# Output stores held behind the next step's W operand, and 80 accumulated output tiles in place of 96, in a layer of scan attention and a quantized feed-forward block

**Profile.** The page is one execution under the profiler, slowest core; times in us unless marked ns, Lnnn a source line. Parts: engine busy times, 40 slices in busy tenths (PEclk is TensorE's granted clock), DMA queues, the critical chain, the costliest instruction groups (busy, mean ns, idle before and its releaser), DMA issues.

```text
span 2881.6 us, 35315 instructions; the slowest of 8 cores (2853.3 to 2881.6 us)
## 1 busy us (share of the span) xinstructions
PE 2764.3 (96%) x12976; PEld 1257.3 (44%) x12976; DVE 1470.1 (51%) x1603; ACT 696.2 (24%) x810; POOL 189.0 (7%) x301
## 2 busy tenths in 40 slices
PE   5999999999999999999999999999999979899968
PEld 3544444444444444444444444444444434344423
DVE  3332456655555555555555555522144654664744
ACT  3343233333333333333333333200000000000000
POOL 1000000000000000000000000000000101001211
PEclk9999999999999999999999999999999989999989
DMA  9742156677777655555555645499926669349683
GB/s 198 195 153 84 56 109 168 161 159 170 177 169 147 169 156 139 144 143 151 134 142 145 161 131 145 130 292 282 320 94 234 154 153 246 149 139 269 159 201 50
DMA packets 207336, 473.78 MB, mean 164 GB/s; under 512 B 16928, under 2 KB 119616, under 8 KB 181184
## 3 DMA queue, kind: packets, MB, share of 16 engines
q1 hardware_dynamic: 129936, 247.50, 28.3%
q0 software_dynamic: 42768, 142.76, 21.6%
q10 hardware_dynamic: 34464, 81.28, 12.8%
HBM read 280.47 MB, written 170.17 MB: 156 GB/s over the span
## 4 chain that ended last, share of the span: by engine, by line
PE 89%; DMA 7%; DVE 2%; issue 1%; ACT 1%; another core or an unknown queue 0%; ACTq 0%; SPq 0%; DVEq 0%; POOL 0%; POOLq 0%
PE ps L374 53%; PE ps L457 19%; PE ps L310 8%; PE ps L405 8%; DMA Wb<-t_scr 3%; DMA y_out<-ot 2%; DMA xp_scr<-xpr 1%; PE ps L296 1%; DVE Wb L912 1%; DMA a_s<-dt_scr 1%; PE ps L285 0%; DVE stat L678 0%; DMA xb<-x_full 0%; ACT xn L480 0%
## 5 line engine op out<-in xcount | busy, mean ns | idle before, releaser
L457 PE MATMUL ps<-Wb,Fs 128*128 128x512 f16 x3136 | 691.4, 384 | 71.3 <-DVE vA L995 55.0
L457 PEld LDWEIGHTS ps<-Wb,Fs 128*128 128x128 f16 x3136 | 309.4, 99 | 453.3 <-issue 92.5
L374 PE MATMUL ps<-X,wop 128*128 128x512 f16 x2048 | 452.6, 379 | 0.4 <-ACT sD L570 0.4
L374 PE MATMUL ps<-X,wr 128*128 128x512 f16 x2048 | 452.7, 379 | 0.0
L374 PE MATMUL ps<-T,wop 128*128 128x512 f16 x2048 | 452.5, 379 | 0.0
L374 PEld LDWEIGHTS ps<-X,wop 128*128 128x128 f16 x2048 | 200.3, 98 | 242.3 <-issue 0.9
L374 PEld LDWEIGHTS ps<-T,wop 128*128 128x128 f16 x2048 | 200.3, 98 | 241.6 <-issue 0.2
L374 PEld LDWEIGHTS ps<-X,wr 128*128 128x128 f16 x2048 | 200.2, 98 | 241.8 <-issue 0.7
L310 PE MATMUL ps<-X,win 128*128 128x512 f16 x1024 | 233.9, 382 | 1.3 <-ACT X L486 1.3
L374 PE MATMUL ps<-T,wr 128*128 128x512 f16 x1024 | 231.5, 379 | 0.0
L405 PE MATMUL ps<-wo,ysT 128*128 128x512 bf16 x1024 | 221.2, 379 | 0.0
(11 more groups left out here) (102 smaller groups left out, 2095.1 us busy)
## 6 DMA issues: line engine op xcount, KB each, us to landing
wr<-wgu POOLq DMA_DIRECT2D x64, 1024.0 KB, 10.2
Fs<-f_scr SPq DMA_DIRECT2D x56, 1024.0 KB, 19.6
t_scr<-wt SPq DMA_DIRECT2D x64, 512.0 KB, 7.3
f_scr<-FB SPq DMA_DIRECT2D x64, 512.0 KB, 5.3
Wb<-t_scr SPq DMA_DIRECT2D x32, 1024.0 KB, 19.1
f_scr<-SO SPq DMA_DIRECT2D x48, 512.0 KB, 4.0
Wb<-wd POOLq DMA_DIRECT2D x24, 1024.0 KB, 11.8
y_out<-ot POOLq DMA_DIRECT2D x96, 256.0 KB, 16.3
```

The source lines that it names most:

```text
L374: inst = TE.matmul(bank(2 * pb + h), lhs[:, kt, :], rhs[:, kt, h * 512:(h + 1) * 512], start=bool(first) and kt == 0, stop=(kt == 7), skip ...
L457: inst = TE.matmul(bank(base + t), F[:, kt, t * P:(t + 1) * P], W[:, kt, :], start=fresh and kt == 0, stop=(kt == 15), skip_group_check=no ...
```

**Timings so far.**

- time, median of 3: 2885.73 us (2885.48 to 2888.56)
- the profiled execution: its time, span of its slowest core: 2883.79 us, 2881.6 us
- spans of the 8 cores: 2853.3 to 2881.6 us
- busy share of TensorE, VectorE, ScalarE, GpSimd: 96%, 51%, 24%, 7%
- chain that ended last, whole span: TensorE 89%, DMA 7%, VectorE 2%
- matmuls of the down product (L457): 3136, 691.4 us busy, 71.3 us idle before them
- one 128 x 512 float32 add on VectorE (L895): 692 ns
- accumulating stores of `y_out`: 96 of 256 KB, median 16.3 us to landing
- W blocks from `t_scr`, by halves: 32 of 1024 KB, median 19.1 us to landing

**Reference program.**

```python
xn = layernorm(x)                                  # x: 4 x 4096 x 2048, float32
xp = einsum('btd,ed->bte', xn, W_in)
dt = softplus(einsum('btd,hd->bth', xp, W_dt) + b_dt)
a  = exp(dt[..., None] * -exp(log_A))              # 32 heads of 64
ys = scan over t of  s[t] = a[t] * s[t-1] + xp[t]  # associative scan
attn = einsum('bte,de->btd', ys, W_out)
fuse = silu((xn @ w_gate) * s_gate) * ((xn @ w_up) * s_up)   # int8 weights, 8192 wide
ffn  = (fuse @ w_down) * s_down                    # 8192 -> 2048, int8 weights
return x + attn + ffn
```

**Modification.** The eight stores of a step's last two output blocks (`j` = 2 and 3) wait in GpSimd's program until the next step's last W block (role 3) has landed; step 6, which has no next step, doesn't wait. Step 5 no longer stores its product to two places: it stores one sum, and copies the product into `acc`, whose old content that sum has just used; step 6 then adds its product to `acc` and stores the sum. So 80 tiles are stored in place of 96, step 5 runs an add and a copy where it ran an add and a second scaling, and step 6 has one more add for each tile.

```diff
--- before.py
+++ after.py
@@ -68,7 +68,7 @@
 BLK_K = (1, 4, 5, 6)
 F_OF = (0, 1, 2, 3, 2, 0, 1)
 W_OF = (0, 1, 2, 1, 0, 2, 3)
-OUT_Q = {1: ((0, 0, 1),), 2: ((1, 0, 1),), 4: ((0, 1, 1),), 5: ((1, 0, 0), (1, 1, 1)), 6: ((1, 0, 0),)}
+OUT_Q = {1: (0, 0), 2: (1, 0), 4: (0, 1), 5: (1, 1), 6: (1, 0)}
 BO = (0, 1, 2, 3, 6, 7, 4, 5)
 
 
@@ -83,14 +83,13 @@
     return b
 
 
-OUTS = [(qi, j, t, i) for qi in range(7) if qi in OUT_Q for j in range(4) for t in range(4)
-        for i in range(len(OUT_Q[qi]))]
+OUTS = [(qi, j, t) for qi in range(7) if qi in OUT_Q for j in range(4) for t in range(4)]
 OUT_NO = {o: n for n, o in enumerate(OUTS)}
 
 
 def out_tile(n):
-    qi, j, t, i = OUTS[n]
-    (T0, N0, _), (ti, ni) = OUT_Q[qi][i], BLK[j]
+    qi, j, t = OUTS[n]
+    (T0, N0), (ti, ni) = OUT_Q[qi], BLK[j]
     return T0 * 1024 + ti * 512 + t * P, N0 * 1024 + ni * QW
 
 
@@ -956,7 +955,7 @@
         set_a, set_b = 4 * (qi % 2), 4 * (1 - qi % 2)
         ti, ni = BLK[j]
         a = acc[ti][:, ni, t, :]
-        n = OUT_NO[qi, j, t, 0] if qi in OUT_Q else None
+        n = OUT_NO.get((qi, j, t))
         VE.wait_ge(s_d, 28 * qi + 4 * BLK_K[j] + t + 1)
         if j == 3:
             src = bank(set_a + t)
@@ -965,24 +964,18 @@
             if qi in (2, 3):
                 VE.tensor_add(out=a, in0=a, in1=src).then_inc(s_rd, 1)
                 if qi == 2:
-                    buf = dve_buf(n)
+                    dve_buf(n)
                     VE.wait_ge(s_rd, rd_no(qi, j, t))
                     dve_store(n, a)
-            elif qi in (1, 4):
-                buf = dve_buf(n)
+                return
+            buf = dve_buf(n)
+            if qi == 5:
+                vchain(VE.tensor_add(out=buf, in0=a, in1=src))
+                VE.tensor_copy(out=a, in_=src).then_inc(s_rd, 1)
+            else:
                 VE.tensor_add(out=buf, in0=a, in1=src).then_inc(s_rd, 1)
                 VE.wait_ge(s_rd, rd_no(qi, j, t))
-                dve_store(n, buf)
-            elif qi == 5:
-                buf = dve_buf(n)
-                dve_store(n, src)
-                buf = dve_buf(n + 1)
-                VE.tensor_add(out=buf, in0=a, in1=src).then_inc(s_rd, 1)
-                VE.wait_ge(s_rd, rd_no(qi, j, t))
-                dve_store(n + 1, buf)
-            else:
-                buf = dve_buf(n)
-                dve_store(n, src)
+            dve_store(n, buf)
             return
         v = (vB if j == 2 else vA)[:, t, :]
         src = bank((set_a if j == 2 else set_b) + t)
@@ -997,26 +990,18 @@
         if qi in (2, 3):
             VE.tensor_add(out=a, in0=a, in1=v).then_inc(s_us, 1)
             if qi == 2:
-                buf = dve_buf(n)
+                dve_buf(n)
                 VE.wait_ge(s_us, 12 * qi + 4 * j + t + 1)
                 dve_store(n, a)
-        elif qi in (1, 4):
-            buf = dve_buf(n)
+            return
+        buf = dve_buf(n)
+        if qi == 5:
+            vchain(VE.tensor_add(out=buf, in0=a, in1=v))
+            VE.tensor_copy(out=a, in_=v).then_inc(s_us, 1)
+        else:
             VE.tensor_add(out=buf, in0=a, in1=v).then_inc(s_us, 1)
             VE.wait_ge(s_us, 12 * qi + 4 * j + t + 1)
-            dve_store(n, buf)
-        elif qi == 5:
-            buf = dve_buf(n)
-            dve_store(n, v)
-            buf = dve_buf(n + 1)
-            VE.tensor_add(out=buf, in0=a, in1=v).then_inc(s_us, 1)
-            VE.wait_ge(s_us, 12 * qi + 4 * j + t + 1)
-            dve_store(n + 1, buf)
-        else:
-            buf = dve_buf(n)
-            dve_store(n, v)
-            VE.wait_ge(s_o, n + 1)
-            VE.engine_nop().then_inc(s_us, 1)
+        dve_store(n, buf)
 
     def dve_down():
         VE.wait_ge(s_sd, 16)
@@ -1097,6 +1082,8 @@
                         pool_W(qi + 1, role, c)
             for n, o in enumerate(OUTS):
                 if o[0] == qi:
+                    if o[1:] == (2, 0) and qi < 6:
+                        w_landed(GP, qi + 1, w_slots(qi + 1)[3])
                     pool_y(n)
         for i in range(NOT):
             GP.wait_ge(s_oy[i], 16 * len(range(i, len(OUTS), NOT)))
```

**Effect.** Run time went down by 2.5%.

| | before | after |
|---|---|---|
| undisturbed timed runs | from 2885.5 us | 2812.9 to 2820.3 us |
| median of all 10 runs beside each other | 2892.97 us | 2820.06 us |
| the profiled execution: time, span of its slowest core | 2883.79, 2881.6 us | 2815.15, 2813.6 us |
| spans of the 8 cores | 2853.3 to 2881.6 us | 2799.7 to 2813.6 us |
| down-product matmuls: busy, idle before them | 691.4, 71.3 us | 679.7, 9.9 us |

The ratio of after to before is 0.9747, with a 95% interval of 0.9733 to 0.9762: 2.5% faster. Some executions of both kernels ran at a lower granted clock and are left out of the ratio; the medians above hold some of them.

What follows compares the result with a forecast made beforehand. TensorE's wait at step starts for W loads slowed by stores was taken as the bound. A 49 us gain, less 7 us for earlier stores and under 1 us at the tail, gave 2844 us, range 2826 to 2865.

Steps and rivals of the forecast that it cites:

- The mechanism that was forecast: Last stage, step starts: taking eight stores per step out of the W loads cuts three gaps from 46 to 17 us.
- the length of a load without the stores: Starts of three steps: W loads at 0.70 of their length, 25.2, 22.2 and 21.1 us.
- The rule that turned a load into a gap: Step starts: TensorE's loss is the load less 17.3 us, which the first two products cover beyond VectorE's own work.
- The stores' share: DMA engines at a step boundary: stores 27.9% beside the loads' 65.9%, so 0.30 of the traffic.
- The 7 us taken off for earlier stores: Step boundaries: stores issued before the held ones still share the engines, so 7 us come off the 49 us gain.
- The 16.3 us of waits for output buffers: Last step: output stores held VectorE for 16.3 us; with sixteen fewer tiles stored, all of it goes.
- The gap of 9 us: Fourth boundary: the remaining 9 us of TensorE's loss shrink to about 5 us, as sixteen fewer tiles are stored.
- The tail: End of the kernel: the added sum costs under 1 us.
- The case for slower: Four step boundaries: loads keep their length, released stores delay F operand and output buffers 11 us each; 2912 us, chance 0.06.

**Why the direction was right and the size wrong.**

The change made the kernel 2.5% faster, ratio 0.9747 (0.9733 to 0.9762). The forecast was 2844 us with a range down to 2826 us; the changed kernel took 2812.9 to 2820.3 us. The mechanism that was forecast, stores taken out of the W loads that TensorE waits for, is the one that acts, and the size was missed. The span was to fall by 41 us and fell by 68.0 us. Of the 27 us between them about 12 are the loads' length, 7 a term taken off for stores that weren't held, and 12 the clock, less 4 at the tail.

**The main cause is the hold.** The third product of a step of the down product waits for a W block of 2 MB that can't be loaded before the old step has ended, and eight accumulating stores used to run ahead of and beside this load. With the hold alone, and 96 tiles as before, three loads fell from 36.0, 31.8 and 30.2 us to about 18 us, TensorE's idle time in the stage from 71.3 to 29.6 us, and the time to 2837.1 us, ratio 0.9843. With the 80 tiles alone the loads stayed at 29 to 34 us, 56.1 us were idle, and the run took 2866.8 us. The fewer tiles do their part at the start of step 6 only: 26.3 us of gaps with 96 tiles, 11.7 us with 80 tiles and no hold, 5.1 us with both. The two parts alone take 41.7 and 15.2 us of idle time, 56.9 us of the 61.4 us that they take together.

**The step that failed: the length of a load without the stores.** It was put at 0.70 of the old length, from the stores' share of the engines' time, so 25.2, 22.2 and 21.1 us; the three loads measured 18.1, 19.0 and 19.2 us. The rule that turned a load into a gap, its length less 17.3 us, held to 0.1 us at all four boundaries (0.7, 1.6, 1.8 and 5.1 us). The stores' share was sound too. During the first load before, from 2303.6 to 2339.6 us:

```profile
q1 hardware_dynamic: 1085, 7.90, 70.5%
q0 software_dynamic: 954, 1.72, 31.6%
```

31.6% of 36.0 us are 11.4 us. What was left out is the backlog. The stores ahead of the load's issue had slowed the blocks in front of it on SyncE's queue too. That queue in the 41.9 us before the issue (2261.7 to 2303.6 us) moved, before (first) and after (second):

```profile
q1 hardware_dynamic: 1109, 8.13, 67.7%
```

```profile
q1 hardware_dynamic: 1303, 9.55, 76.1%
```

1.42 MB more were done when the W load was issued, and 6.04 MB in place of 7.90 MB were moved until it landed. At 2.9 us for each MB (98.2% of 18.0 us for 6.04 MB) those 1.86 MB are 5.4 us. With the 11.4 us that makes 16.8 of the 18 us; the loads' own pace beside the stores, 3.2 us for each MB, can account for the rest. At the next two boundaries the same two terms come to about 15 and 13 us where the loads fell by 12.8 and 11.0 us; there the loads took 2.9 us for each MB before and 3.0 to 3.1 us after, so the sum is good to some 2 us. Holding only the last four stores bears the backlog out: at the first boundary they brought less than a third of the gain, 34.4 to 29.2 us. With the four ahead of them free, 7.90 MB of loads were still moved until the landing, the 5.4 us of backlog, and 4.7 us went to these stores beside the load; together that is 10.1 of the 11.2 us by which this load exceeds 18.1 us.

**The 7 us taken off for earlier stores were not there.** By the time the W load was issued the unheld stores of the step had landed, and the stores' queue moved nothing during any of the four loads. What they cost in the 42 us ahead of it, where they had 17.6% of the engines, was not separated.

**At step 6 the number came out, but not for the reason given.** The 16.3 us of waits for output buffers were to go with the sixteen fewer tiles, and did. The gap of 9 us was to shrink to about 5 us for the same reason, without a sum, and measured 5.1 us. But with the 80 tiles alone it was 11.7 us behind a load of 29.1 us; the hold shortened the load to 22.5 us, and so the gap. That this term fits is in part luck.

**The clock was left out of the sum.** The matmuls' busy time fell from 691.4 to 679.7 us, 11.7 us that the forecast had no term for, though the trace before showed it: behind the gaps of 18.7 and 14.4 us the granted clock was 0.83 and 0.87, and 55 and 57 matmuls ran in 14 us in place of 65. In shorter stretches behind the first of these gaps both levels are seen, 0.50 (1.2 GHz) and then 1.00 (2.4 GHz):

```profile
2349.40:2351.00 1.60, 1.60 (x4) 0.50 0.00 0
2351.00:2353.00 2.00, 2.00 (x6) 0.50 0.37 24
2353.00:2355.00 2.00, 2.00 (x8) 0.73 0.72 110
2355.00:2357.00 2.00, 2.00 (x11) 1.00 0.99 117
```

The largest piece fell at the start of step 6: between its waits three groups of 16 matmuls took 6.2, 5.0 and 5.5 us at granted clocks of 0.57, 0.72 and 0.65, where 16 take 3.5 us at 1.00, which is 6.4 of the 11.7 us. With the hold alone both cases stand in one kernel: in the 30 us behind the first held boundary (a gap of 0.7 us) the granted clock was 1.00, behind the start of step 6 (26.3 us of gaps) 0.95. The Trainium skill, "TensorE: Matmul & The Clock Gate", section "What's actually happening", says that the clock is gated to half when the engine idles and that activity releases it; the granted clock of these stretches agrees.

**The tail, put at under 1 us for an added sum, cost about 5 us.** From the last matmul to the end 14.2 us passed, 9.3 us before. It comes with the 80-tile form: 13.9 us with the 80 tiles alone, 9.3 us with the hold alone. The added sum and the wait behind it are 1.2 us of it; why the end came 3 to 4 us later behind the last store was not settled.

**The case for slower did not come.** It said that the loads would keep their length and the released stores would delay the next step, for 2912 us. The released stores did fill the engines, 93.4% of the 23 us behind the landing, but VectorE waited for none of them: an output buffer is written again only 11 tiles later.

**Why the stores were so dear.** They accumulate. With plain stores of the same bytes, 80 tiles and no hold the loads took 19.5 to 20.6 us and 11.5 us were idle, near the held kernel's 18.1 to 22.5 us and 9.9 us. An accumulating MB took 6.7 us of all engines and a plain one 2.5 us. So the hold hides a cost of the accumulating transfer, not of the bytes stored. How much of it is the adding and how much the smaller packets that came with it, 1.8 KB against 3.2 KB, was not separated. The Trainium skill, "Collectives: The Full Stack", section "The bandwidth ceiling: the fold count and why AG ≠ RS ≠ AR", explains for the steps of a ring collective that one that adds reads two sources where one that copies reads one, and gives a measured ratio of 1.93 between their bandwidths; for the stores here it is 6.7 / 2.5 = 2.7, the measurement decides for this case, and the direction agrees. No run here shows the two reads.

**What to carry to other kernels.**

Where the next stage's first operand can be loaded only when the old stage ends, hold back every transfer that nobody waits for until that operand has landed, and check that the buffers so held aren't needed sooner; accumulating stores above all, which here cost 2.7 times a plain one. To size the gain, count the transfers that run ahead of the critical load as well as those beside it, since they make the blocks in front of it late. And price a gap of TensorE with the slower matmuls behind it: here 11.7 us on top of 61.4 us.

**What the hardware showed that was not expected.**

An accumulating store of 256 KB had a price of its own even with little else running (1.05 MB of loads): 2.74 MB took 93.4% of all 16 engines for 23 us, 7.8 us for each MB, against 2.9 us for each MB of the loads in the 18 us before. And with plain stores four of the eight cores ran their last 320 matmuls in 84 us against 71.1 us: from 2750 us on, without a gap, their granted clock was 0.81, while on the other four it was 1.00 from 2750 to 2780 us. What lowered it is open.
